# Attention halves of an adaLN block in a new order, with one normalization chain per half and three banks

**Profile.** How to read it: one execution, slowest core, us unless ns; L and a number is a source line. 1 busy time by engine, 2 the same in 40 slices (tenths; PEclk the granted TensorE clock), 3 DMA queues, 4 the chain that set the end, 5 groups by cost and what they waited for, 6 DMA issues and landing times.

```text
span 1167.3 us, 17311 instructions
## 1 busy us (share of the span) xinstructions
PE 1060.7 (91%) x5732; PEld 826.8 (71%) x5732; DVE 844.6 (72%) x1606; ACT 531.2 (46%) x842; POOL 259.0 (22%) x220
## 2 busy tenths in 40 slices
PE   4999798999899999678989999999999999999994
PEld 3767576777677777365767777777787778777883
DVE  5353666586758655888997887877878878788774
ACT  4354251514151513325656546555464455554542
POOL 0000201020102010412532152241421513324233
PEclk9999898999999999778999999999999999999997
DMA  9202203030302020535740103021030120200203
GB/s 369 98 8 104 82 1 109 1 118 0 109 0 82 1 73 28 155 105 113 143 115 1 37 1 118 1 82 37 2 118 0 32 86 1 82 0 1 82 1 118
DMA packets 23062, 76.24 MB, mean 65 GB/s; under 512 B 5573, under 2 KB 6981, under 8 KB 17482
## 3 DMA queue, kind: packets, MB, share of 16 engines
q1 hardware_dynamic: 20008, 59.63, 17.0%
q10 hardware_dynamic: 1970, 8.36, 1.8%
q0 software_dynamic: 1008, 7.34, 1.5%
HBM read 58.46 MB, written 16.86 MB: 65 GB/s over the span
## 4 chain that ended last, share of the span: by engine, by line
PE 69%; DVE 17%; issue 7%; ACT 3%; DMA 2%; POOL 1%; SPq 1%; DVEq 0%; ACTq 0%
PE bank L111 64%; DVE acc L1396 4%; PE bank L1440 1%; PE bank L840 1%; DVE qn_lo L645 1%; DVE full L631 1%; PE bank L819 1%; DMA wmod_sb<-in_wmod 1%; ACT q_exp L438 1%; DMA gb_all<-gate_rows 1%; ACT q_sb L448 1%; DVE rsqrt_work L97 1%; DVE raw L1345 1%; PE bank L830 1%; DMA down_scale<-in_down_scales 1%
## 5 line engine op out<-in xcount | busy, mean ns | idle before, releaser
L1396 DVE SCALAR_TENSOR_TENSOR acc<-bank,scale,acc 128x512 f32<-128x512 f32 x528 | 365.1, 743 | 106.2 <-PE bank L111 73.0
L111 PE MATMUL bank<-h_hi,gu_w 128*128 128x512 f32 x704 | 282.6, 401 | 20.0 <-DVE acc L1396 14.4
L111 PE MATMUL bank<-h_lo,gu_w 128*128 128x512 f32 x704 | 278.1, 395 | 0.0
L111 PE MATMUL bank<-down_w,hid_hi 128*128 128x512 f32 x704 | 219.8, 393 | 2.5 <-POOL hid_lo L1210 2.5
L1210 POOL TENSOR_TENSOR hid_lo<-gate,hid_hi 128x512 fp32r<-128x512 f32 x88 | 113.8, 1293 | 366.0 <-ACT hid_hi L1274 366.0
L111 PEld LDWEIGHTS bank<-h_hi,gu_w 128*128 128x128 f32 x704 | 133.1, 189 | 59.5 <-DVE acc L1396 17.7
L111 PEld LDWEIGHTS bank<-down_w,hid_hi 128*128 128x128 f32 x704 | 131.6, 188 | 33.8 <-issue 2.9
L111 PEld LDWEIGHTS bank<-h_lo,gu_w 128*128 128x128 f32 x704 | 133.1, 189 | 28.2
L111 PE MATMUL bank<-down_w,hid_lo 128*128 128x512 f32 x352 | 137.9, 392 | 0.0
L1274 ACT ACTIVATE hid_hi<-gate 128x512 fp32r<-128x512 f32 x88 | 55.7, 633 | 166.5 <-DVE gate L1379 156.8
L1300 ACT ACTIVATE acc<-bank,scale 128x512 f32<-128x512 f32 x176 | 110.8, 681 | 25.1 <-DVE x L654 15.3
(11 more groups left out here) (160 smaller groups left out, 1770.5 us busy)
## 6 DMA issues: line engine op xcount, KB each, us to landing
raw<-in_gu_down_words SPq DMA_DIRECT2D x88, 96.0 KB, 3.6
x_in<-x_after_attention SPq DMA_DIRECT2D x8, 1028.0 KB, 4.8
x_res<-x_after_attention SPq DMA_DIRECT2D x8, 1028.0 KB, 6.1
x_in<-in_x SPq DMA_DIRECT2D x8, 1024.0 KB, 5.8
x<-in_x SPq DMA_DIRECT2D x8, 1024.0 KB, 5.4
out<-o_sb POOLq DMA_DIRECT2D x7, 1024.0 KB, 9.3
x_after_attention<-x ACTq DMA_DIRECT2D x6, 1028.0 KB, 3.9
wmod_sb<-in_wmod SPq DMA_DIRECT2D x4, 1024.0 KB, 20.5
```

The source lines that it names most:

```text
L111: last = nc.tensor.matmul(out, stationary, moving, start=start_first and i == 0, stop=stop_last and i == len(parts) - 1)
L1396: nc.vector.scalar_tensor_tensor(acc[s][u][:], part[(2 * g + u) % 4][:], scale[:, u, f, g:g + 1], acc[s][u][:], ALU.mult, ALU.add).then_in ...
```

**Timings so far.**

| | us |
|---|---|
| median of 3 runs | 1167.6 (1167.01 to 1168.19) |
| the profiled execution | 1168.99 |
| its span, first to last instruction | 1167.3 |
| PE busy | 1060.7 |
| DVE busy | 844.6 |
| ACT busy | 531.2 |
| POOL busy | 259.0 |

**Computes.**

```python
mod = (_silu(L0_c) @ L0_wmod).reshape(L0_c.shape[0], 6, 1, -1)
sa, ca, ga, sb, cb, gb = (mod[:, 0], mod[:, 1], mod[:, 2], mod[:, 3], mod[:, 4], mod[:, 5])
h = _layernorm(x, axis=-1) * (1 + ca) + sa
Q = jax.nn.elu(Q) + 1.0
K = jax.nn.elu(K) + 1.0
KV = jnp.einsum('bhsd,bhse->bhde', K, V)
QKV = jnp.einsum('bhsd,bhde->bhse', Q, KV)
K_sum = jnp.sum(K, axis=-2)
QK_sum = jnp.einsum('bhsd,bhd->bhs', Q, K_sum)
out = QKV / (QK_sum[..., None] + 1e-08)
x = x + ga * _L0_attn_ref(h, ...)
h = _layernorm(x, axis=-1) * (1 + cb) + sb
x = x + gb * _L0_ffn_ref(h, ...)
```

**Modification.** The two normalization chains of a half become one over eight columns, behind the second key rows; the leaving block's factors are copied to it by `hand_out`, and its store is issued behind the third key rows of the next half. All four statistics follow the first key rows. Keys wait for each chunk of h, outputs for each chunk of the scaled queries; where nothing has left before, keys and values alternate by chunk. Queries go through banks 2, 3, 6, 2 and outputs through banks 3, 6, 2, 6; bank 6 also holds the denominators, which move behind the second key product. Spreading products run two ahead, the transposes of the next rows' first two chunks move ahead of the last query product, and kv is finished behind the outputs. A split of h waits for the last query product, which still reads the old one. POOL's additions wait for the hand-out, SP's loads have a new order, and the loop over batches is unrolled. The leaving part keeps its order but for these copies. The core of the diff (functions `run` on DVE and then on PE):

```diff
+    q_banks = (banks[2], banks[3], banks[6], banks[2])
+    o_banks = (banks[3], banks[6], banks[2], banks[6])
...
-    NORM_TILES = ((0,), (1, 2), (3,), ())
+    NORM_TILES = {2: (0, 1), 3: (2, 3)}
...
-        with eng.Fori(1, BATCH - 1) as b:
-            emit(b, b - 1, True)
-        emit(BATCH - 1, BATCH - 2, False)
+        for b in range(1, BATCH):
+            emit(b, b - 1, b + 1 < BATCH)
...
-        with sp.Fori(1, BATCH) as b:
-            load_batch(b)
-            load_leaving(b - 1)
-        load_leaving(BATCH - 1, last=True)
+        for b in range(BATCH):
+            if b + 1 < BATCH:
+                load_x(b + 1, 0)
+            if b > 0:
+                load_x2(b - 1, 1)
+            if b + 1 < BATCH:
+                load_x(b + 1, 1)
+                load_mod(b + 1)
+            load_x2(b, 0)
+            load_ga(b)
+        then["start"]()
+        store(sp, BATCH - 2, JB - 1)
+        load_x2(BATCH - 1, 1)
+        then["load_second"]()
...
+        def load_ga(e):
+            if e == 0:
+                sp.wait_ge(q_ready, NC)
+            wait(sp, m_read, KC * e)
...
+            if e == 0:
+                make_ga_bo(0)
+                pool.wait_ge(norm_ready, b * JB + 2)
+                add_bias(0, 0)
+            if b is not None:
+                pool.wait_ge(x2_ready, e * JB + 1)
+                add_bias(e, 1)
+                make_ga_bo(e + 1)
+                add_bias(e + 1, 0)
+            else:
+                add_bias(e, 1)
...
+                        if next_in:
+                            for i in NORM_TILES.get(t, ()):
+                                normalize(*following(b, j), i)
+                        if t == 2 and e is not None and (e, j) != (0, 0):
+                            store(act, *before(e, j))
                     for k in range(KC):
+                        if next_in and k == KC - 1:
+                            for c in range(2):
+                                modulate(*following(b, j), c)
                         take_q(b, e, j, k)
-                        if next_in:
-                            for t in NORM_TILES[k]:
-                                normalize(*following(b, j), t)
                 if next_in:
-                    for c in range(KC):
+                    for c in range(2, KC):
...
-                elif e is not None:
-                    store(act, e, j)
...
+            c = slice(0 if "left" in columns else TT, 2 * TT if "x" in columns else TT)
...
+        def hand_out(n, j):
+            dve.wait_ge(norm_ready, n + 1)
+            nc.vector.tensor_copy(x2[j][:, :, D:D + 2], pair[:, 0:TT, :]).then_inc(x2_ready, 1)
...
+            if c == 0 and (b, j) != (0, 0):
+                dve.wait_ge(q_product, b * NC + j * KC)
...
-        def finish_leaving(e, j, last):
-            dve.wait_ge(out_steps, last)
-            normalization(outs, x2[j][:, :, D], x2[j][:, :, D + 1]).then_inc(x2_ready, 1)
...
+        MAKE_M = {1: (0,), 2: (1,), 3: (2, 3)}
+        marks = {}
+        def run(b, e, more):
             for j in range(JB):
+                next_in = j + 1 < JB or more
+                left = e is not None and (e, j) != (0, 0)
+                n = b * JB + j
                 for t in range(TT):
+                    take_k(b, j, t)
+                    if t == 0:
+                        if next_in:
+                            for i in range(TT):
+                                statistics(*following(b, j), i)
+                        if e is not None and j == 0:
+                            take_kv_t(e)
+                    if t == 1:
+                        if next_in:
+                            dve.wait_ge(x_stats, n + 2)
+                        if left:
+                            dve.wait_ge(out_steps, marks[before(e, j)])
+                        if next_in or left:
+                            normalization(n + 1, ("x",) * next_in + ("left",) * left)
+                        if left:
+                            hand_out(n + 1, before(e, j)[1])
+                        if e is None and j == 0:
+                            split_weights(2, "wq")
+                            dve.wait_ge(late_loaded, 48)
+                    if e is not None and j == 0:
+                        for k in MAKE_M.get(t, ()):
+                            make_m(e, k)
+                            split(e, None, k, False)
+                    if t == 2 and e is not None:
                         reciprocal(e, j)
+                if e is not None:
+                    for k in range(2):
+                        scale_q(e, j, k)
+                        split(e, j, k, False)
                 for k in range(KC):
+                    if next_in and k == KC - 1:
+                        for c in range(2):
+                            split_h(*following(b, j), c)
+                    take_q(b, j, k)
+                    if e is not None and k + 2 < KC:
+                        scale_q(e, j, k + 2)
+                        split(e, j, k + 2, False)
                 if e is None and j == 0:
                     take_rows(1)
+                if not more and j == JB - 1:
+                    finish_kv(b)
                 for t in range(TT):
+                    if next_in and t < 2:
+                        split_h(*following(b, j), t + 2)
                     if e is not None:
+                        marks[e, j] = take_o(b, e, j, t)
+                if next_in:
+                    splits.end()
+                if more and j == JB - 1:
+                    finish_kv(b)
                 if e is None and j == 0:
                     take_cols(1)
                     take_rows(2)
                     make_gates()
+            if not more:
+                take_kv_t(b)
+                dve.wait_ge(out_steps, marks[e, JB - 1])
+                normalization(NT_HALVES, ("left",))
+                hand_out(NT_HALVES, JB - 1)
...
+            elif left:
+                pe.wait_ge(o_read, (pb - 1) * NT + pj * TT + 2 + 3)
...
+            def chunk_of_h(c):
+                if t == 0:
+                    pe.wait_ge(h_ready, b * NC + j * KC + c + 1)
+            def v_bank():
+                if t > 0:
+                    pe.wait_ge(v_ready, n)
+                elif e is None and j > 0:
+                    pe.wait_ge(cols_ready, 8)
+                if first:
+                    pe.wait_ge(cols_ready, 4)
+                    pe.wait_ge(lo_ready, 2)
+            nc.tensor.matmul(prod[0][:], ones_rows[:], bk_rows[:], start=True, stop=False)
+            if t == 0 and not left and not first:
+                v_bank()
+                for c in range(KC):
+                    chunk_of_h(c)
+                    k_last = products(wk, prod[0][:], c, True)
+                    v_last = products(wv, prod[1][:], c, False)
+                k_last.then_inc(k_product, 1)
+                v_last.then_inc(v_product, 1)
+            else:
+                for c in range(KC):
+                    chunk_of_h(c)
+                    k_last = products(wk, prod[0][:], c, True)
+                k_last.then_inc(k_product, 1)
+                v_bank()
+                for c in range(KC):
+                    v_last = products(wv, prod[1][:], c, False)
+                v_last.then_inc(v_product, 1)
...
+            elif k == 2 and (b, j) == (0, 1):
+                pe.wait_ge(gates_ready, 1)
+            elif k == 3:
+                pe.wait_ge(q_ready, n - 2)
...
-                pe.wait_ge(m_read, KC * (e + 1))
-            elif k >= 2:
+            if k < 2:
+                pe.wait_ge(m_read, KC * e + k + 3)
+            else:
...
+            into = prod[t % 2] if b is None else o_banks[t]
...
+            elif t < 3:
+                pe.wait_ge(q_ready, b * NC + j * KC + t + 2)
+                pe.wait_ge(o_read, n - 2 + 3)
+                if t == 0:
+                    pe.wait_ge(m_ready, KC * e + k + 1)
+                    pe.wait_ge(qn_ready, e * NC + j * KC + k + 1)
+                hi, lo = qn_hi[:, k, s], qn_lo[:, k, s]
+                last = split_matmul(nc, into[:], [(hi, m_hi[:, k, :]), (hi, m_lo[:, k, :]), (lo, m_hi[:, k, :])],
+                                    k == 0, k == KC - 1)
+            last.then_inc(o_product, 1)
...
+        TIMES_WO = {1: (0, 1), 2: (2, 3)}
+        def turn_kv(b, e):
+            pe.wait_ge(kv_ready, KC * (e + 1))
+            if b is not None:
+                pe.wait_ge(h_full_ready, b * NC + KC - 1)
+            for k in range(KC):
+                last = nc.tensor.transpose(turn[0][:, k * P:(k + 1) * P], kv_sb[:, k, :], ident)
+            last.then_inc(kv_turned, 1)
+        def run(b, e, more):
+            for j in range(JB):
+                next_in = j + 1 < JB or more
+                for t in range(TT):
+                    project_kv(b, e, j, t)
+                    if e is not None:
+                        if t == 0 and j == 0:
+                            turn_kv(b, e)
+                        if t == 1:
```

(60 more changed lines are left out.)

268 lines of the change are left out of this document (92 added, 176 removed).

**Effect.** Change in run time: -2.6%.

The changed kernel takes 1136.99 us (1135.16 to 1139.44) where the one before took 1167.3 beside it: ratio 0.9736, 95% interval 0.9722 to 0.9749, 30.3 us less. The forecast was 1142.7, 24.9 less. The profiled execution took 1135.16 us, 33.8 less than the profiled one before.

What follows compares the result with a forecast made beforehand. PE bounds the attention of batches 1 to 3, standing still 18.3 us in 16 waits, each ended by DVE. Terms 9.5 + 4.7 + 8.8 - 3.3 + 5.5 + 0 - 0.3 = 24.9 us gained, forecast 1142.7; range 1134 to 1157.

Steps and rivals of the forecast that it cites:

- The long stop and its clock: PE's three long waits in second halves go, 9.5 us gained, and half of the half-clock work behind, 4.7 us.
- The three-in-a-row reading: At each long wait, normalization chain, POOL's bias additions and ACT's store stand in a row ahead of PE's next product.
- the sign on the clock: Sign of being right: no granted clock below 1 between batch 1's first products and the leaving part.
- Small waits: PE's waits on q, qn, kv_t and the spread banks, 8.8 us, all taken as gained; bounds 5 and 10.
- The new wait: First halves: second spreading product waits for late m products on DVE, 1.1 us three times, 3.3 lost; bounds 2 and 5.
- Entry into batch 1: Waits for modulated chunks and half clock cost 8.3 us; 2.8 stay, so 5.5 gained; bounds 3 and 7.
- Start: Batch 0: first products some 2 us earlier, a lead lost again at the next block's load; 0, bounds -2 and +2.
- Loops written out: Unrolled batch loop adds instructions, but straight code from 361 to 472 us shows no wait from issue: 0.
- Rival 1: POOL's additions hold DVE in second halves; 3.6 us reach PE three times, 10.8 us less gain, 1154; 13%.
- Rivals 2 and 4: 2: long stops return at a half's first key rows, 1157 at most, 7%. 4: x loads late, slower, 1203, 5%.
- Rival 3: Banks and chunks were not what the small waits waited for; their 8.8 us stay, 1151; 6%.

Runs made afterwards that it cites:

- the kernel with both moves: Kernel before with loops written out, GpSimd's additions later and ScalarE's store of x2 later, attention order otherwise as before: 1151.62 us, ratio 0.9854.
- the two-bank kernel: Changed kernel with queries and output products back on two banks in turn (2, 3, 2, 3) and the waits this needs: 1146.98 us, ratio 0.9813.

**Why the prediction was right, step by step.**

- **The long stop and its clock** (9.5 + 4.7). Right in kind and size: 15.8 measured by moving additions and store alone, some 1 of it the wait on kv_t, so near 14.8 for 14.2. The three-in-a-row reading holds, but not as a sum of shares: either part alone takes 12 to 14 us (the store beside written-out loops), because the stop is only what exceeds the cover. The line that the waits on k_sb from 130 us on fall under 1.5 held: none is left. So did the sign on the clock, but only from 122.3 us on: batch 1's first products themselves ran at 0.50.
- **Small waits** (8.8, bounds 5 to 10): mis-sized. Behind the kernel with both moves, 8.4 us at equal work are left to the rest, and the new wait costs 3.5 within that, so the small waits gave 11.9, and some 13 with the one on kv_t: above the upper bound. The step that failed is "restarting after each wait costs about 0.1 us", for which the prediction names no row: 12 waits listed with 7.9 us went, and if each cost the 0.28 more that was measured at the spreading product, that is 11.3. Which edit took them is shown only in part: the third bank is worth 3.9 us, the chunks of qn and m 0.5. The waits on qn, 5.3 us listed in the old order, come back neither with two banks nor, but for 0.3, with whole waits. So the new order as a whole took them (spreading products two ahead, scaled chunks and transposes moved); that is by elimination, and which of these moves did it no run separates.
- **The new wait** (3.3): listed 2.7, in cost 3.5; it went when m's third product was moved, so the cause named was right.
- **Entry into batch 1** (5.5, bounds 3 to 7): 2.8 at equal work, just below the lower bound. The two stops came nearly as worked out (2.20 and 0.95 for 2.0 and 0.8). What failed is that the sum charged nothing for the clock behind the first: 3.40 us of products at 0.50, 1.7 lost. The bound of 3 had allowed for it.
- **Start** (0, -2 to +2): 3.7 gained in one profile, 1.8 lost in the other. The stop ahead of the turn of rows, and the clock that may fall behind it, were not seen; the upper bound was too near, and the loss came close to the lower one.
- **Loops written out** (0): by itself in the old order 6.8 us in the stretch, 5.6 of them through the race at the chain. That row showed the additions 0.04 us ahead of a link; it should have been read as a knife's edge. It adds nothing to the sum, as the long stop is counted once.
- **Rival 1** (additions hold DVE): the holding is there (1.67 us above), and no wait follows, not even with the additions on the chain. The rule of the Trainium skill (SBUF — State Buffer, Who interferes with whom) agrees with that row: two SBUF inputs on DVE and a GpSimd operation that reads SBUF exclude each other. The stretch gained 22.5, where this rival left some 9: it costs PE nothing. Rivals 2 and 4: no key rows late, no wait of DVE on x_in between 130 and 442 us. Rival 3 falls as a whole, since the small waits are gone; the two-bank kernel shows it for the banks, while the chunks, 0.5 us, were hardly what was waited for.

In the profile, 33.8 us less, the parts came as 3.7 at the start for 0 forecast, 2.8 at the entry for 5.5, 24.2 behind it for 19.7, and 3.1 in the leaving part for a loss of 0.3. The entry's error has the opposite sign of the others and hid a part of them; that the median came as near as 24.9 for 30.3 is in part luck. The last output product ended at 442 us, where the prediction had it near 447. The start varies with the clock from run to run; from 430 to 560 us, where the leaving part is, 20.5 us are at the lower clock instead of 34.1.

**What to carry to other kernels.**

When several things stand in a row ahead of a stop, moving any one of them may take nearly all of it: try the one-line move first; here two moves gave about half of what the whole reordering gave. Count a wait of TensorE as its listed time plus the overlap of products that it breaks, some 0.3 us here, and look what clock follows it. Where the time varies at the start, measure between two points of the trace that no early wait can reach.

**What had not been expected of the hardware.**

- A shift of 0.06 us between a chain on DVE and additions on POOL changed how many links were held from three to two, 1.0 to 1.3 us each, and with the clock behind it that was some 5.6 us of the stretch.
- A wait of PE of 0.89 us cost 0.28 us more than its idle time in the table: products that follow each other began 0.23 us apart and lasted 0.50.
- After a stop of 1.4 us ahead of the turn of rows the clock fell to its lower level for 10.2 us in one execution of the changed kernel and stayed up in another (0.83 and 1.00 from 60 to 90 us); in the variants it was low for 3.4 or 10.2 us, or not at all. After the stops of 0.9 us in the stretch it never fell.
